# Attention sums turned in 32x32 blocks by VectorE, and eleven tiles for gate and value, in a two-block decoder on one core

## The diff under test

VectorE turns the bank of sums and totals itself, from PSUM to SBUF, as 32x32 blocks within the 128x512 tile, and frees the bank there. It normalizes from SBUF and turns the 128x256 result back in blocks, into `at` for `l0` and `c` and into `yb` for `x0`. The twelve steps of TensorE and ScalarE that made the turns and copies (`T1`, `T2`, `e`, `at`) are gone, and VectorE has a step more for each attention (`t`). So that the turned tile holds all channels of a token in a fixed order, the matmuls with the values write their 128 or 256 columns in blocks of 32 with a gap of 32, and the rows of two projection weights are permuted to fit. In the feed-forward layer gate and value have five whole tiles each and share an eleventh, gate in its lower 64 partitions and value in its upper; the half tile has a multiplication of its own. The lists of steps of TensorE, ScalarE and VectorE and the numbers of the banks are rewritten throughout; of them the diff shows one line of TensorE's on each side.

```diff
--- before.py
+++ after.py
...
-l0_V0a.4:1 l0_V0b.4 l0_V1a.4 l0_V1b.4 c_S0.2:64 l0_T1.4 f_gu0.3:2 f_gu1.3:0 l0_T2.4 l0_S1.5:64 l0_o.4:1 c_mx.2:0 m_b.1:2 f_o.3:3 c_P0.2:60 x0_S0.4:42
...
+l1_V0b.2 l0_qkv.5:4 m_xT.1:6 x0_P1.3:20 l1_o.2:7 m_a.1:6 l0_P0.4:42 x0_V0.3:7 x0_V1.3 m_o.0:0 l0_P1.4:46 l0_V0a.4:1 l0_V0b.4 c_xT.2:0 l0_S0.5:24 c_qg.2:0
...
-        w_gu, w_dn = sb("w_gu", [128, KT, 2 * FT * 128]), sb("w_dn", [128, FT, D])
+        w_gu, w_dn = sb("w_gu", [128, KT, 2 * INTER]), sb("w_dn", [128, FT, D])
...
-        sums_ready, turned, normal_ready, turned_back = (per_u(n) for n in ("sums_ready", "turned", "normal_ready", "turned_back"))
-        bc_gs, bc_us, bc_ds = (scales[:, 0:FT * 128], scales[:, FT * 128:2 * FT * 128], scales[:, 2 * FT * 128:2 * FT * 128 + D])
+        at_ready, half_ready = per_u("at_ready"), per_u("half_ready")
+        bc_gs, bc_us, bc_ds = (scales[:, 0:INTER], scales[:, INTER:2 * INTER], scales[:, 2 * INTER:2 * INTER + D])
...
                     src = at_bank(slot)[:, 0:D].rearrange("p (k n) -> p k n", k=KT)
                     nc.scalar.activation(at[u][:, :, :], src, ACT.Copy).then_inc(bank_free[slot], 1)
-                elif stage in ("l0_e", "x0_e", "c_e"):
-                    layer = stage[:-2]
-                    wait_p_freed(act, w, {"l0": "l0_P1", "x0": "x0_P1", "c": "c_P0"}[layer], 1)
-                    slot = place(w, SUMS_OF[layer])
-                    nc.scalar.activation(sums_space(u), at_bank(slot)[:, 0:512], ACT.Copy).then_inc(sums_ready[u], 1)
-                elif stage in ("l0_at", "c_at"):
-                    layer = stage[:-3]
-                    wait_use(act, w, turned_back, ATT_USE[layer], 3)
-                    slot = place(w, SUMS_OF[layer])
-                    nc.scalar.activation(at[u][:, :, :], at_bank(slot)[:, 0:D].rearrange("p (k n) -> p k n", k=KT), ACT.Copy).then_inc(bank_free[slot], 1)
                 elif stage == "m_a":
...
             def scale_ffn():
                 dve.wait_ge(ffn_loaded, N_FFN)
-                nc.vector.memset(bc_gs[:, INTER:FT * 128], 0.0).then_inc(f_scaled, 1)
-                nc.vector.memset(bc_us[:, INTER:FT * 128], 0.0).then_inc(f_scaled, 1)
-                dve.wait_ge(f_scaled, 2)
                 for k in range(KT):
-                    for first, tiles, by, tile in ((0, 4, bc_gs, 0), (512, 4, bc_us, 0), (1024, 2, bc_gs, 4), (1280, 2, bc_us, 4)):
-                        cols = w_gu[:, k, first:first + 128 * tiles]
-                        nc.vector.tensor_tensor(cols, cols, by[:, 128 * tile:128 * (tile + tiles)], ALU.mult).then_inc(f_scaled, 1)
+                    for first, n, by, at_scale in ((0, 512, bc_gs, 0), (512, 512, bc_us, 0), (1024, 192, bc_gs, 512), (1216, 64, bc_us, 640), (1280, 128, bc_us, 512)):
+                        cols = w_gu[:, k, first:first + n]
+                        nc.vector.tensor_tensor(cols, cols, by[:, at_scale:at_scale + n], ALU.mult).then_inc(f_scaled, 1)
                 for j in range(FT):
                     nc.vector.scalar_tensor_tensor(w_dn[:, j, :], w_dn[:, j, :], 0.5, bc_ds, ALU.mult, ALU.mult).then_inc(f_scaled, 1)
+                dve.wait_ge(f_scaled, 5 * KT + FT)
+                for u in range(U):
+                    nc.vector.memset(ht[u][64:128, 5 * 128:FT * 128], 0.0).then_inc(f_scaled, 1)
...
                 link(ins)
+            def turn(w, layer):
+                wait_p_freed(dve, w, {"l0": "l0_P1", "x0": "x0_P1", "c": "c_P0"}[layer], 1)
+                slot = place(w, SUMS_OF[layer])
+                nc.vector.transpose(sums_space(w.u), at_bank(slot)[:, 0:512]).then_inc(bank_free[slot], 1)
             def normalize(w, layer):
-                u, slot = w.u, place(w, SUMS_OF[layer])
-                wait_use(dve, w, turned, ATT_USE[layer], 3)
+                u = w.u
+                wait_freed(dve, w, SUMS_OF[layer])
                 heads, dim = (H0, HD0) if layer == "l0" else (16, HD1)
-                sums = at_bank(slot)[:, 0:512].rearrange("p (h c) -> p h c", h=heads)
+                sums = sums_space(u).rearrange("p (h c) -> p h c", h=heads)
                 total, each = sums[:, :, dim:dim + 1], rc[u][:, 0:heads].unsqueeze(2)
                 if layer == "c":
                     link(nc.vector.tensor_scalar(each, total, 1e-30, None, ALU.max))
                     link(nc.vector.reciprocal(each, each))
                 else:
                     link(nc.vector.reciprocal(each, total))
+                dst = normal_space(u).rearrange("p (h c) -> p h c", h=heads)
+                link(nc.vector.tensor_tensor(dst, sums[:, :, 0:dim], each.broadcast_to([128, heads, dim]), ALU.mult))
                 if layer == "x0":
-                    dst = normal_space(u).rearrange("p (a i c) -> p i a c", i=2, c=HD1)
-                    sums = at_bank(slot)[:, 0:512].rearrange("p (i a c) -> p i a c", i=2, a=8)[:, :, :, 0:HD1]
-                    by = rc[u][:, 0:heads].rearrange("p (i a) -> p i a", i=2).unsqueeze(3).broadcast_to([128, 2, 8, HD1])
+                    link(nc.vector.transpose(yb[u][:, :], normal_space(u)))
                 else:
-                    dst = normal_space(u).rearrange("p (h c) -> p h c", h=heads)
-                    sums, by = sums[:, :, 0:dim], each.broadcast_to([128, heads, dim])
-                nc.vector.tensor_tensor(dst, sums, by, ALU.mult).then_inc(normal_ready[u], 1)
+                    nc.vector.transpose(at[u][:, :, :].rearrange("p k n -> p (k n)"), normal_space(u)).then_inc(at_ready[u], 1)
...
                     layer_norm(w, stage[:-3])
                 elif stage == "l0_k":
+                    wait_batch_before(dve, w, at_ready, 2)
                     s = wait_full(dve, w, "l0_qkv")
...
                     max_parts(w, "x0_S1" if stage == "x0_mx" else "c_S0", nm[u][:, 0:16].rearrange("p (g r) -> p g r", g=4),
                               parts[:, :, 0:4], parts[:, :, 8:12])
+                elif stage in ("l0_t", "x0_t", "c_t"):
+                    turn(w, stage[:-2])
                 elif stage in ("l0_n", "x0_n", "c_n"):
                     normalize(w, stage[:-2])
                 elif stage == "x0_r":
-                    wait_use(dve, w, turned_back, ATT_USE["x0"], 3)
-                    slot = place(w, "x0_V0")
-                    link_freed(nc.vector.tensor_tensor(yb[u][:, :], at_bank(slot)[:, 0:D], xs[u][:, :], ALU.add), w, "x0_V0")
+                    link(nc.vector.tensor_tensor(yb[u][:, :], yb[u][:, :], xs[u][:, :], ALU.add))
                     statistics(u)
...
                     wait_use(dve, w, tanh_ready, c + 1, 2)
                     link(nc.vector.scalar_tensor_tensor(space, space, 1.0, at_bank(s)[:, 0:n], ALU.add, ALU.mult))
-                    nc.vector.tensor_tensor(ht[u][:, first:first + n], space, at_bank(s)[:, n:2 * n], ALU.mult).then_inc(bank_free[s], 1)
+                    if c == 0:
+                        nc.vector.tensor_tensor(ht[u][:, 0:512], space, at_bank(s)[:, 512:1024], ALU.mult).then_inc(bank_free[s], 1)
+                    else:
+                        nc.vector.tensor_tensor(ht[u][0:64, 640:768], space[0:64, 128:256], at_bank(s)[64:128, 128:256], ALU.mult).then_inc(half_ready[u], 1)
+                        nc.vector.tensor_tensor(ht[u][:, 512:640], space[:, 0:128], at_bank(s)[:, 256:384], ALU.mult).then_inc(bank_free[s], 1)
                 elif stage in ("l1_P0a", "l1_P0b"):
...
                     work = [(j, vc[u][:, 8 * b + 4 * k + j, :], 512 * b + 128 * j, 2 * k + b, k == 0 and b == 0) for b in range(2) for j in range(4)]
                 for to, v, src, tile, start in work:
-                    ins = nc.tensor.matmul(at_bank(slot)[32 * to:32 * to + 32, 128 * tile:128 * tile + 128], v,
-                                           pb[:, p, src:src + 128], start=start, stop=True, skip_group_check=True)
+                    dst = at_bank(slot)[32 * to:32 * to + 32, 128 * tile:128 * tile + 128]
+                    if layer != "l1":
+                        dst = at_bank(slot)[32 * to:32 * to + 32, D * (tile // 2):D * (tile // 2) + D].rearrange("p (b i n) -> p b i n", i=2, n=32)[:, :, tile % 2, :]
+                    ins = nc.tensor.matmul(dst, v, pb[:, p, src:src + 128], start=start, stop=True, skip_group_check=True)
                 ins.then_inc(p_free[p], 1)
...
                 for i in range(2):
                     for g in range(4):
-                        ins = nc.tensor.matmul(at_bank(slot)[32 * g:32 * g + 32, D * i:D * i + D], vx[u][:, 8 * half + 2 * g + i, :],
+                        dst = at_bank(slot)[32 * g:32 * g + 32, 0:512].rearrange("p (b i n) -> p b i n", i=2, n=32)[:, :, i, :]
+                        ins = nc.tensor.matmul(dst, vx[u][:, 8 * half + 2 * g + i, :],
                                                pb[:, ps[g // 2], 512 * (g % 2) + D * i:512 * (g % 2) + D * i + D],
                                                start=(half == 0 and i == 0), stop=True, skip_group_check=True)
                         if i == 1 and g % 2:
```

(67 more changed lines are left out.)

187 lines of the change are left out of this document (73 added, 114 removed).

## The computation

```python
def _layernorm(x, axis=-1, eps=1e-05):
    m = jnp.mean(x, axis=axis, keepdims=True)
    v = jnp.var(x, axis=axis, keepdims=True)
    return (x - m) / jnp.sqrt(v + eps)
...
        g = jnp.einsum('th,ih->ti', xf, gate_w) * gate_s
        u = jnp.einsum('th,ih->ti', xf, up_w) * up_s
        hdn = jax.nn.silu(g) * u
        out = jnp.einsum('ti,hi->th', hdn, down_w) * down_s
...
    x = _layernorm(x + _L0_attn_ref(x, L0_attn_W_attn, L0_attn_b_attn, L0_attn_W_proj, L0_attn_b_proj), axis=-1)
    x = _layernorm(x + _L0_xattn_ref(x, ctx_2048, ctx_2048), axis=-1)
    x = _layernorm(x + _L0_ffn_ref(x, L0_ffn_gate_w, L0_ffn_up_w, L0_ffn_down_w, L0_ffn_gate_s, L0_ffn_up_s, L0_ffn_down_s), axis=-1)
    x = _layernorm(x + _L1_attn_ref(x, L1_attn_w_qkv, L1_attn_b_qkv, L1_attn_w_out, L1_attn_b_out), axis=-1)
    x = _layernorm(x + _L1_xattn_ref(x, ctx_2048, mask_BxS2_bk0, L1_xattn_norm_w, L1_xattn_wq, L1_xattn_wk, L1_xattn_wv, L1_xattn_wo, L1_xattn_wg), axis=-1)
    x = _layernorm(x + _L1_ffn_ref(x, L1_ffn_weight, L1_ffn_lora_A, L1_ffn_lora_B, L1_ffn_router_w), axis=-1)
```

## Where the time went without the edit

| what | value |
|---|---|
| time, median of 3 runs | 821.16 us (820.57 to 821.69) |
| time of the profiled execution | 821.05 us |
| its span in the trace | 819.2 us |
| TensorE matmul, busy | 768.4 us (94%) |
| VectorE, busy | 553.5 us (68%) |
| ScalarE, busy | 326.6 us (40%) |
| GpSimd, busy | 95.3 us (12%) |
| mean granted clock of TensorE | 0.979 |
| chain that ended last | PE 85%, DVE 6%, issue 4%, ACT 3%, POOL 1% |

### One profiled run, no edit

One profiled execution on the slowest core, in us unless ns is written; L12 is line 12 of the kernel. 1 busy time (PEld: TensorE's weight loads), 2 busy tenths in 40 slices (PEclk: granted clock), 3 DMA queues, 4 the chain that ended last, 5 costly groups with the idle time before them and its releaser, 6 DMA issues.

```text
span 819.2 us, 26434 instructions
## 1 busy us (share of the span) xinstructions
PE 768.4 (94%) x11588; PEld 612.3 (75%) x11588; DVE 553.5 (68%) x1290; ACT 326.6 (40%) x641; POOL 95.3 (12%) x188
## 2 busy tenths in 40 slices
PE   6779999999999999999999999999999999999864
PEld 5557687877877887787778787787878878787743
DVE  3747566776767677676767768685876868574654
ACT  1242535345352534435252443626244352624320
POOL 3001010011010101001010100101010010101010
PEclk9899999999999999999999999999999999999986
DMA  8900010100101010010101001010101000000000
GB/s 266 368 4 2 3 47 3 47 2 9 48 9 47 9 47 9 2 48 10 47 8 48 8 19 31 9 47 10 47 9 24 26 9 2 9 1 2 8 7 13
DMA packets 20001, 27.98 MB, mean 34 GB/s; under 512 B 6320, under 2 KB 14256, under 8 KB 19760
## 3 DMA queue, kind: packets, MB, share of 16 engines
q1 hardware_dynamic: 19888, 26.29, 10.2%
HBM read 24.18 MB, written 2.10 MB: 32 GB/s over the span
## 4 chain that ended last, share of the span: by engine, by line
PE 85%; DVE 6%; issue 4%; ACT 3%; POOL 1%; DMA 0%; SPq 0%; POOLq 0%; ACTq 0%; DVEq 0%
PE psum L804 16%; PE psum L797 11%; PE psum L1050 11%; PE psum L918 8%; PE psum L831 5%; PE psum L839 4%; PE psum L873 4%; PE psum L860 3%; PE psum L933 3%; PE psum L944 3%; PE psum L818 3%; PE psum L851 2%; PE psum L790 2%; PE psum L889 2%; ACT pb L508 2%
## 5 line engine op out<-in xcount | busy, mean ns | idle before, releaser
L619 DVE TENSOR_REDUCE nm<-psum 128x8 f32<-128x1024 f32 (+1 forms) x160 | 190.2, 1219 | 42.3 <-PE psum L818 16.5
L462 POOL TENSOR_TENSOR st<-st,small 128x1 f32<-128x1 f32 x112 | 62.7, 560 | 667.4 <-DVE st L629 666.0
L1050 PE MATMUL psum<-xt,w_gu 128*128 128x128 f32 x768 | 89.0, 275 | 0.6 <-ACT xt L492 0.5
L1050 PEld LDWEIGHTS psum<-xt,w_gu 128*128 128x128 f32 x768 | 87.2, 192 | 1.4 <-issue 0.7
L508 ACT ACTIVATE pb<-psum,small 128x1024 f32<-128x1024 f32 x64 | 70.3, 1113 | 39.3 <-PE psum L818 21.3
L508 ACT ACTIVATE pb<-psum 128x1024 f32<-128x1024 f32 x64 | 62.2, 1023 | 39.4 <-PE psum L864 37.2
L641 DVE TENSOR_SCALAR xs<-yb,st 128x256 f32<-128x256 f32 x96 | 44.1, 459 | 28.1 <-POOL st L462 28.1
L918 PE MATMUL psum<-pb,v 128*32 128x128 f32 x1536 | 53.0, 280 | 0.7 <-DVE pb L759 0.4
L552 ACT ACTIVATE kz<-psum 128x512 f32<-128x512 f32 (+1 forms) x32 | 15.7, 490 | 94.9 <-PE psum L1050 94.9
L497 ACT ACTIVATE qt<-psum,small 128x128 f32<-128x128 f32 x64 | 20.0, 363 | 84.0 <-PE psum L804 84.0
L508 ACT ACTIVATE pb<-psum,mk 128x1024 f32<-128x1024 f32 x32 | 33.9, 1110 | 43.7 <-PE psum L880 32.1
(11 more groups left out here) (134 smaller groups left out, 1381.7 us busy)
## 6 DMA issues: line engine op xcount, KB each, us to landing
xo<-in_xo SPq DMA_DIRECT2D x16, 512.0 KB, 4.5
xa<-in_xa SPq DMA_DIRECT2D x16, 256.0 KB, 2.9
xa<-in_xa SPq DMA_DIRECT2D x16, 128.0 KB, 2.1
out<-xs SPq DMA_DIRECT2D x16, 128.0 KB, 1.7
w_gu<-in_w_gu SPq DMA_DIRECT2D x1, 1536.0 KB, 9.9
decay<-in_decay SPq DMA_DIRECT2D x1, 1024.0 KB, 9.8
w_dn<-in_w_dn SPq DMA_DIRECT2D x1, 768.0 KB, 11.0
w_qk<-in_w_qk SPq DMA_DIRECT2D x2, 256.0 KB, 3.3
```

The lines of the kernel that those rows point to most:

```text
L462: nc.gpsimd.tensor_tensor(st[w.u][:, 11:12], st[w.u][:, 10:11], minus_half, ALU.pow).then_inc(rstd_ready[w.u], 1)
L619: nc.vector.tensor_reduce(dst, at_bank(s).rearrange(dims, **kw), AX.X, ALU.max, negate=True).then_inc(bank_free[s], 1)
L1050: ins = nc.tensor.matmul(at_bank(s)[:, 128 * a:128 * a + 128], w_gu[:, k, first + 128 * a:first + 128 * a + 128], xt[u][:, k, :], start=(k ...
```

## On the chip

The kernel now needs 3.3% less time.

| | before | after |
|---|---|---|
| time, median of 4 runs | 821.28 us (820.57 to 821.69) | 793.52 us (792.81 to 796.09) |
| ratio, 95% interval | | 0.9669 (0.9646 to 0.9691) |
| span of the profiled execution | 819.2 us | 791.9 us |
| TensorE matmul, busy | 768.4 us | 729.0 us |
| TensorE idle (span less busy) | 50.8 us | 62.9 us |

The change makes the kernel 3.3% faster, by 27 us (27.3 us between the two traces, 27.8 us between the medians). TensorE lost 39.4 us of busy time, and its idle time grew by 12.1 us.

The account below looks back on a forecast made before the run. TensorE was taken to set the pace, its saved time coming off nearly one for one while VectorE stays below it. 821.2 - 35.3 (TensorE work) + 5 (late VectorE answers) - 2 (end) = 789 us, range 779 to 804 us.

Parts of the forecast that it names:

- The transposes, 31.7 us: On TensorE, six transposes removed from each of 48 attentions, 0.66 us of the chain each time, 31.7 us saved.
- The twelfth tile, 3.6 us: In the gate and value step, two of TensorE's 24 matmuls go, 32 in all, saving 3.6 us.
- The turns on VectorE, 53 us: Added to VectorE per attention: a 128x512 turn at 0.69 us and a 128x256 turn at 0.42 us, 53 us.
- The strongest way to a slower kernel: VectorE's turns out of PSUM cost four times an ordinary operation, 4.4 us per attention: near 840 us; slower given 0.06.
- A loss of 5 us for late answers of VectorE: TensorE waits more often for a maximum, norm or decay product from VectorE, which runs in order: 5 us lost.
- 2 us won at the end: From 760 us on, sums no longer pass ScalarE, TensorE and VectorE in turn: perhaps 2 us gained.

## Review

### Why the prediction was right, and where its terms were not

**The main cause.** TensorE sets this kernel's pace, and the change takes work from it: its busy time fell by 39.4 us, from 768.4 to 729.0 us. With the 288 transposes given back to the changed kernel, on a constant tile whose result nobody waits for, one run took 825.66 us, 0.8% above the kernel before on the same chip (819.02 us) and 34 us above what the changed kernel would take there (791.9 us, by its ratio): the time taken from TensorE is what makes the kernel faster. 27 us of the 39.4 us arrive, because TensorE's idle time grew from 50.8 to 62.9 us. That so much arrives needs the rewritten lists of steps: with the same operations in the lists of before only 12 us did. New lists for the operations of before were not tried, but the rewritten lists alone did not pay: with the transposes back they were no faster than the kernel before.

**The forecast of 789 us, 779 to 804, against 793.5.** Direction, mechanism and range held. The sum was 821.2 - 35.3 + 5 - 2, and its terms came out as follows.

- *The transposes, 31.7 us.* The size was right: given back, they cost 34 us, and six of them mostly 0.66 to 0.81 us of the chain, where 0.66 had been counted.
- *The twelfth tile, 3.6 us.* Mis-sized, by half where it is taken alone. The 48 pieces of 5.36 us in the chain were read as 48 matmuls; they are the 24 matmuls of a batch, of which each leaves two records. A tile is 5.36 / 12 = 0.45 us a batch, 7.1 us in all. Alone, on the kernel before, leaving the tile out brought 6.0 us (4.3 to 7.6). In the changed kernel itself this step's piece of the chain fell from 5.36 to 5.11 us a batch, 4 us in all, so the tile's worth there lies between 4 and 7 us.
- *The turns on VectorE, 53 us.* Right: 711 and 445 ns a turn where 690 and 420 had been assumed, and VectorE's busy time went from 553.5 to 606.7 us. The strongest way to a slower kernel, turns at four times that cost, is ruled out by the same figures.
- *A loss of 5 us for late answers of VectorE, and 2 us won at the end.* Mis-sized: the idle time of TensorE grew by 12.1 us, 5 in the first 80 us, 4 between 80 and 640 us, and 3 at the end, where 2 us had been expected as a gain. The gain at the end was there, 4.4 us of waits for TensorE's own turns are gone, but its waits for layer norms there grew from 3.9 to 8.2 us. VectorE's load explains a part of the new idle time at most: with 47.5 us of maxima taken off VectorE TensorE was idle for 59.0 us in place of 62.9, and the changed kernel took 790.94 us, a ratio of 0.9647 beside 0.9669, with intervals that overlap. The largest waits between 80 and 640 us did not move at all (3.6 us for layer norms, 2.2 us for row maxima); that they come from the order of the steps is argued, not shown.
- *What the sum left out: the lists.* With all operations of the change but the lists of steps and banks of before, the kernel took 808.02 us, a ratio of 0.9854 (0.9825 to 0.9884): 12 us less than before and not 27. So the rewritten lists carry some 15 of the 27 us. The argument that TensorE's time comes off one for one holds only where the others' answers are in time: in the old lists TensorE was idle for 71.8 us (804.8 - 733.0), with waits between 80 and 640 us for the keys of the linear attention (4.9 us), its decay products (2.5) and the hidden channels (1.9). Taking 47 us of maxima off VectorE there brought the ratio to 0.9782 (0.9752 to 0.9812), 6 us; the other 9 us are the order and the banks. The forecast met its range because the lists had been fitted again, which it had not weighed; with the operations in the lists of before it would have been 19 us off, and outside the range.

That 789 came within 5 us is in part luck: the time taken from TensorE was put 4 us too low (35.3 against 39.4 us of busy time) and the new idle time 9 us too low (5 - 2 against 12.1 us), and the two stand against each other.

**What stays open.** The 5 us of idle time at the start. TensorE's wait for the first turn, 7.9 us, looks like its cause, but taking it away does not help. With the scaling of the feed-forward weights left out ahead of it the wait fell to 2.2 us and the ratio was 0.9685 (0.9665 to 0.9705), no different. In that trace TensorE stood for 3.3 us at another place and ran at a granted clock of 0.50 from 28 to 40 us, so the turn started only 1.3 us earlier. With the scaling moved behind the first layer norm the kernel was slower, 0.9734 (0.9704 to 0.9764): TensorE waited for loads (3.2 us) and for maxima behind the scaling (3.5 us) in place of the turn. Why TensorE stood for the 3.3 us is not known.

### What to carry to other kernels

Work taken from the engine that sets the pace comes off the end only as far as the others' answers move up with it: after such a change the order of the steps has to be made again. Here the same operations brought 12 us in the old lists and 27 us in new ones. Before a group of matmuls is priced by its records, the records should be divided by the matmuls that the program issues. A wait that looks like pure loss should be tested by removing what is waited for: here another wait and a lower clock, or the next waits, took its place.

### What the runs showed of the hardware

- VectorE's turn of float32 in 32x32 blocks costs little more than an elementwise operation of its size: 711 ns beside 686 for 128x512 from PSUM, 445 beside 424 for 128x256 (from SBUF for the turn). By these figures a further column costs a turn an estimated 1.04 ns (266 ns for 256) and an elementwise operation 1.02 ns. The Trainium skill, in "Vector Engine (DVE) Microarchitecture Reference", section 3.8, says that the transposing array keeps up one element per cycle and lane; the trace agrees in so far as a column costs a turn no more than it costs an elementwise operation, and how long a cycle is no run here shows.
- The Trainium skill's page "VectorE: DVE Perf Modes", in "The three transpose paths", gives 311 ns for 128x128 in bf16 on VectorE, in 32x32 blocks only, and 390 ns on TensorE. Here a turn of four times that size in float32 takes 711 ns on VectorE, and four TensorE transposes took 0.44 to 0.59 us of the chain before the change. In this stream, then, VectorE is the dearer engine for it, where the page has it as the quicker one, and the change pays because VectorE had the time to spare.
- Matmuls that write PSUM in blocks of 32 columns with gaps of 32 cost no more than those that write in one piece: 285 ns a record after beside 287 before for the values of the masked cross attention, 382 and 382 ns for the first cross attention's, whose 32 records take 1.86 us of the chain in both kernels.
- After TensorE's waits at the start its granted clock falls to 0.50, the lower of its two levels (1.2 GHz). In the changed kernel TensorE is idle for the 7 us from 28 to 35 us, and the clock is 0.50 from 32 to 40 us. With the scaling moved it is 0.50 from 46 to 50 us, and 16 records of matmuls take 3.51 us there in place of 1.98.
